# Routing by whole heads over two PSUM banks, in a cross-attention and expert-mixture kernel

### What is the reference?

```python
x = x + xattn(layernorm(x), ctx)      # x: 16 x 256 x 128, ctx: 16 x 64 x 128; 16 heads of 8; softmax over 64 keys
x = x + ffn(layernorm(x))

def ffn(x):                           # 8 heads; 32 keys on each of two sides, so 32 x 32 = 1024 experts
    x_norm = x * rsqrt(mean(x * x) + EPS) * norm_w
    q = (x_norm @ wq).reshape(B, T, 8, 2, 128)
    sim = einsum('bthpd,hkpd->pbthk', q, keys)
    s1, i1 = top_k(sim[0], 16);  s2, i2 = top_k(sim[1], 16)
    final_scores, pk = top_k(s1[:, None] + s2[None, :], 16)      # of 16 x 16 sums, for each head
    idx = take(i1 * 32 + i2, pk)
    hidden = gelu(x_norm . expert_down[idx]) * relu(final_scores)
    return sum over heads and kept experts of hidden * expert_up[idx]
```

### What was edited?

A tile-head is one product over two neighbouring banks (1024 columns): one `find_below` on ScalarE, one `add_kept` or `keep` behind it. The hidden values of a tile, too, are one product. GpSimd forms no pair sums; all 32 tile-heads go through TensorE, 11 of them drained by ScalarE and 21 by VectorE. The margin is subtracted from the candidates on GpSimd, so that the 16th best is itself the threshold, and VectorE's `set_cut` goes. `not_top` is read from PSUM. The attention scores are products of 32 rows each (4 heads), the key blocks shrink from 16 to 4 per batch, and VectorE shifts all scores. The residual is added by TensorE in PSUM, the second norm reads it there, and ScalarE copies it out. Two loads move to ScalarE's queue. `PLACES` and all orders are new (left out below).

```diff
-BELOW = -float(2 ** 40)
-TINY = 1e-37
+BELOW = -float(2 ** 70)
 MARGIN = float(2 ** -20)
-LOWEST = -3.0e38
...
-ACT_HEADS = ((1, 3, 7), (1, 4, 7), (2, 4, 6), (4,))
-
-POOL_HEADS = ((0, 6), (3,), (0,), (0,))
-DVE_HEADS = tuple(tuple(h for h in range(RH) if h not in a + p) for a, p in zip(ACT_HEADS, POOL_HEADS))
...
+ACT_HEADS = ((1, 4, 6), (1, 4, 6), (1, 4, 6), (1, 4))
...
-KEEP_WARM = {
-    ('scores', 0, 0): 2,
-}
...
+WIDTH = {"scores": 2, "pairs": 2, "lowered": 2, "hidden": 2}
...
-            def score(t, s):
...
+            def score(t):
+
+                ps = [claim("scores", t, s) for s in range(2)]
...
+                for n in range(2):
+                    for s in range(2):
+                        g = 2 * s + n
+                        rows = slice(g * GROUP_ROWS, (g + 1) * GROUP_ROWS)
+                        mm = pe.matmul(ps[s][:, n * BANK:n * BANK + GROUP * CTX], qT[rows, t, :],
+                                       k_blocks[rows, t // BATCH_TILES].rearrange("p h k -> p (h k)"),
+                                       start=True, stop=True)
+                        if n == 1:
+                            give(mm, "scores", t, s)
...
+                pe.matmul(ps[:, 0:D], attnT[:, t, :], woT, start=True, stop=False, skip_group_check=True)
+                pe.wait_ge(x_biased[t], 1)
+                give(pe.matmul(ps[:, 0:D], ident, x_bias[:, t, :], start=False, stop=True, skip_group_check=True),
+                     "proj", t)
...
-            def pair(t, s, h):
...
+            def pair(t, h):
+
+                ps = claim("pairs", t, h)
...
                 pe.wait_ge(spread_ready, 1)
...
-            def lower(t, s, h):
...
+                for s in range(2):
+                    mm = pe.matmul(ps[:, s * BANK:(s + 1) * BANK], simsT[:, t, h, :], spread[:, s * BANK:(s + 1) * BANK],
+                                   start=True, stop=False, skip_group_check=True)
+                give(mm, "pairs", t, h)
+
+            def lower(t, h):
+
+                b = PLACES["pairs", t, h]
+                masks[b // 2] += 1
+                pe.wait_ge(below_ready[b // 2], masks[b // 2])
+                for s in range(2):
+                    mm = pe.matmul(bank(b + s), below_ident[:], below[:, b // 2, s * BANK:(s + 1) * BANK],
+                                   start=False, stop=True, skip_group_check=True)
+                give(mm, "lowered", t, h)
...
+            def load():
+                act.dma_start(for_q[:], for_q_in).then_inc(for_q_loaded, 16)
+                act.dma_start(for_out[:], for_out_in).then_inc(for_out_loaded, 16)
...
+            def copy_x1(t):
+
+                p = product(act, "proj", t)
+                act.wait_ge(xn_ready[t], 1)
+                nc.scalar.activation(x1[:, t, :], p.ps[:, 0:D], ACT.Identity).then_inc(p.done, 1)
...
-            def find_below(t, s, h):
...
+            def gelu(t):
+                p = product(act, "hidden", t)
+                nc.scalar.activation(geluT[:, t].rearrange("p s e -> p (s e)"), p.ps[:], ACT.Gelu).then_inc(p.done, 1)
...
+            def find_below(t, h):
+
+                p = product(act, "pairs", t, h)
+                act.wait_ge(cut_ready[h // HALF_CHUNKS][t], h % HALF_CHUNKS + 1)
+                nc.scalar.activation(below[:, p.bank // 2, :], p.ps[:], ACT.Relu, scale=-1.0,
+                                     bias=best[:, t, h, TOP - 1:TOP]).then_inc(below_ready[p.bank // 2], 1)
...
-            def shift_copied(t, s):
...
+                k = step(nc.gpsimd.tensor_scalar(margin[:, t, hs], top_sim[:, t, hs], MARGIN, 1.0, ALU.mult, ALU.mult))
+                pool.wait_ge(pool_step, k)
+                k = step(nc.gpsimd.tensor_tensor(lists_low[:, t, hs], sorted8[:, t, hs],
+                                                 margin[:, t, hs].unsqueeze(2).unsqueeze(3).to_broadcast([P, n, 2, MAX8]),
+                                                 ALU.subtract))
                 side0, side1 = (sims[:, t, hs, s, :] for s in range(2))
-                top0, top1 = (sorted8[:, t, hs, s, 0:1].to_broadcast([P, n, NK]) for s in range(2))
+                top0, top1 = (lists_low[:, t, hs, s, 0:1].to_broadcast([P, n, NK]) for s in range(2))
+                pool.wait_ge(pool_step, k)
...
-            def pair_sums(t, n):
...
+            def norm_attended(t):
+                variance(1, t, product(dve, "proj", t).ps[:, 0:D])
...
-                normalise(1, t, x1, xn, xn_ready)
+                normalise(1, t, products["proj", t].ps[:, 0:D], xn, xn_ready)
...
-                    shape = [P, HEADS, CTX]
-                    nc.vector.scalar_tensor_tensor(k_blocks[:, b], p.ps[:, 0:CTX].unsqueeze(1).to_broadcast(shape), bk,
-                                                   head_mask.unsqueeze(2).to_broadcast(shape), ALU.add, ALU.mult)
+                shape = [P, GROUP, CTX]
+                nc.vector.scalar_tensor_tensor(k_blocks[:, b], p.ps[:, 0:CTX].unsqueeze(1).to_broadcast(shape), bk,
+                                               head_mask.unsqueeze(2).to_broadcast(shape), ALU.add, ALU.mult)
...
-            def residual(t):
...
-                nc.vector.tensor_tensor(not_top[:, t, hs, :], sims[:, t, hs, 0, :],
-                                        sorted8[:, t, hs, 0, 0:1].to_broadcast([P, RH // 2, NK]),
-                                        ALU.is_lt).then_inc(lists_sorted[q][t], 1)
+                p = products["sims", t]
+                ins = nc.vector.tensor_tensor(not_top[:, t, hs, :],
+                                              p.ps.rearrange("p (h s k) -> p h s k", h=RH, s=2)[:, hs, 0, :],
+                                              sorted8[:, t, hs, 0, 0:1].to_broadcast([P, RH // 2, NK]), ALU.is_lt)
+                sorted_halves[t] = sorted_halves.get(t, 0) + 1
+                if sorted_halves[t] == 2:
+                    ins.then_inc(p.done, 1)
+                nc.vector.tensor_reduce(top_sim[:, t, hs], sorted8[:, t, hs, :, 0], AX.X,
+                                        ALU.max).then_inc(lists_sorted[q][t], 1)
...
                     reached[t, h] = step(nc.vector.match_replace(cands_rest[:, h, :], best[:, t, h, 0:MAX8],
-                                                                 cands[:, t, h, :], LOWEST))
+                                                                 cands[:, t, h, :], 0.0))
...
-            def set_cut(t):
...
-            def keep_sums(t, n):
...
-            def add_kept(t, s, h):
...
+            def add_kept(t, h):
+
+                p = product(dve, "lowered", t, h)
+                total = kept_dve(t)
+                if t in summed:
+                    was_drained(dve, "lowered", t, summed[t])
                     ins = nc.vector.scalar_tensor_tensor(total, p.ps[:], 0.0, total, ALU.max, ALU.add)
                 else:
                     ins = nc.vector.tensor_scalar(total, p.ps[:], 0.0, None, ALU.max)
                 ins.then_inc(p.done, 1)
```

More of the change, by code:

```diff
@@ L22 @@
 HALF_HEADS = HEADS // 2
+GROUP = 4
+GROUP_ROWS = GROUP * DK
+GROUPS = HEADS // GROUP
 EPS = 1e-5
@@ L75 @@
 WARM_UPS = 7
-KEEP_WARM = {
-    ('scores', 0, 0): 2,
-}
+SLOTS = BANKS // 2
+WIDTH = {"scores": 2, "pairs": 2, "lowered": 2, "hidden": 2}
 PLACES = {}
[L83 to L97, removed]
@@ L98 @@
-PLACES.update({("hidden", t, s): b for t, of_t in enumerate(((6, 0), (1, 2), (4, 1), (1, 5)))
-               for s, b in enumerate(of_t)})
-PLACES.update({("pairs", t, s, h): b for t, of_t in enumerate((
[4 rows of a table removed]
[L105 to L108, removed]
+PLACES.update({("kv", *at): b for at, b in {
+    (0,): 0, (1,): 5}.items()})
@@ new lines @@
+PLACES["sim_w",] = 7
+PLACES.update({("y", *at): b for at, b in {
+    (0,): 2, (1,): 1, (2,): 6, (3,): 4}.items()})
+PLACES.update({("q", *at): b for at, b in {
+    (0,): 1, (1,): 3, (2,): 5, (3,): 2}.items()})
+PLACES.update({("scores", *at): b for at, b in {
+    (0, 0): 4, (0, 1): 6, (1, 0): 0, (1, 1): 2, (2, 0): 0, (2, 1): 4, (3, 0): 0, (3, 1): 2}.items()})
+PLACES.update({("probs", *at): b for at, b in {
+    (0, 0): 4, (0, 1): 6, (1, 0): 2, (1, 1): 6, (2, 0): 4, (2, 1): 4, (3, 0): 1, (3, 1): 4}.items()})
@@ new lines @@
+PLACES.update({("attn", *at): b for at, b in {
+    (0,): 4, (1,): 6, (2,): 7, (3,): 4}.items()})
+PLACES.update({("attnT", *at): b for at, b in {
+    (0,): 3, (1,): 5, (2,): 1, (3,): 1}.items()})
+PLACES.update({("proj", *at): b for at, b in {
+    (0,): 3, (1,): 6, (2,): 1, (3,): 5}.items()})
+PLACES.update({("norm", *at): b for at, b in {
+    (0,): 4, (1,): 0, (2,): 4, (3,): 4}.items()})
+PLACES.update({("sims", *at): b for at, b in {
+    (0,): 5, (1,): 0, (2,): 4, (3,): 4}.items()})
+PLACES.update({("simsT", *at): b for at, b in {
+    (0, 0): 1, (0, 1): 5, (1, 0): 5, (1, 1): 5, (2, 0): 0, (2, 1): 5, (3, 0): 2, (3, 1): 6}.items()})
@@ L109 @@
+PLACES.update({("hidden", *at): b for at, b in {
+    (0,): 0, (1,): 2, (2,): 4, (3,): 4}.items()})
+PLACES.update({("pairs", *at): b for at, b in {
[3 rows of a table added]
```

(112 more changed lines are left out.)

297 lines of the change are left out of this document (89 added, 208 removed), and 7 rows, old and new, of the table PLACES.

### What did one profiled run look like?

How to read it: one execution, slowest core, us unless ns; L and a number is a source line. 1 busy time by engine, 2 the same in 40 slices (tenths; PEclk the granted TensorE clock), 3 DMA queues, 4 the chain that set the end, 5 groups by cost and what they waited for, 6 DMA issues and landing times.

```text
span 111.4 us, 1961 instructions; the slowest of 8 cores (109.3 to 111.4 us)
## 1 busy us (share of the span) xinstructions
PE 95.0 (85%) x529; PEld 67.5 (61%) x529; DVE 90.2 (81%) x322; ACT 70.2 (63%) x133; POOL 70.8 (64%) x111
## 2 busy tenths in 40 slices
PE   5593999999999999699885868986999909999991
PEld 2161459966698986368462527652676605858991
DVE  0419933146899999999999998898999999979961
ACT  4050035458609869699948967489999926889300
POOL 1537203028689824599894989674999999467400
PEclk9999557999999999999999985599999997699999
DMA  3899970000000000000000000000000000000001
GB/s 70 132 264 298 303 275 3 0 6 0 3 0 0 6 0 0 3 3 0 0 3 0 0 6 0 0 0 0 0 0 26 0 6 0 3 24 0 0 10 37
DMA packets 2426, 4.12 MB, mean 37 GB/s; under 512 B 240, under 2 KB 1776, under 8 KB 2288
## 3 DMA queue, kind: packets, MB, share of 16 engines
q1 hardware_dynamic: 2416, 4.01, 13.0%
HBM read 3.75 MB, written 0.26 MB: 36 GB/s over the span
## 4 chain that ended last, share of the span: by engine, by line
DVE 44%; PE 37%; issue 8%; DMA 5%; ACT 2%; SPq 2%; ACTq 0%; DVEq 0%
PE bank L343 7%; PE bank L460 6%; DVE scores L909 5%; PE bank L417 5%; PE bank L431 5%; DVE sorted L859 5%; DVE cands_rest L875 5%; DMA x_in<-in_x 5%; DVE kept_more L898 4%; PE bank L312 4%; PE bank L425 4%; DVE not_top L863 3%; DVE best L872 3%; DVE best L879 3%; DVE scores L911 3%
## 5 line engine op out<-in xcount | busy, mean ns | idle before, releaser
L608 ACT ACTIVATE below<-bank,steep_cut 128x512 bf16<-128x512 f32 x54 | 35.0, 714 | 9.1 <-PE bank L417 4.8
L417 PE MATMUL bank<-spread,simsT 128*128 128x512 f32 x54 | 24.4, 524 | 4.1 <-DVE scores L909 2.9
L425 PE MATMUL bank<-below,below_ident 128*128 128x512 bf16 x54 | 19.9, 400 | 3.3 <-ACT below L608 3.1
L909 DVE SCALAR_TENSOR_TENSOR scores<-bank,scores 128x512 f32<-128x512 f32 x26 | 16.7, 682 | 0.6 <-PE bank L425 0.6
L742 POOL TENSOR_TENSOR probsT<-probsT,wqT 128x512 f32<-128x512 f32 x8 | 11.9, 1489 | 6.3 <-ACT probsT L615 3.2
L417 PEld LDWEIGHTS bank<-spread,simsT 128*128 128x128 f32 x54 | 10.6, 211 | 6.9 <-DVE scores L909 4.2
L425 PEld LDWEIGHTS bank<-below,below_ident 128*128 128x128 bf16 x54 | 5.1, 100 | 12.3 <-ACT below L608 9.4
L343 PE MATMUL bank<-k_blocks,qT 128*128 128x512 f32 x16 | 10.1, 728 | 1.9 <-DVE v_blocks L809 1.9
L672 POOL TENSOR_SCALAR var_eps<-mean_var 128x1 f32<-128x1 f32 x8 | 1.7, 214 | 14.2 <-DVE mean_var L779 14.0
L742 POOL TENSOR_TENSOR probsT<-probsT,kept_more 128x512 f32<-128x512 f32 x8 | 10.2, 1277 | 0.1
L460 PEld LDWEIGHTS bank<-up,geluT 128*128 128x128 f32 x64 | 9.2, 216 | 0.5
(11 more groups left out here) (92 smaller groups left out, 212.9 us busy)
## 6 DMA issues: line engine op xcount, KB each, us to landing
wqT<-in_wqT SPq DMA_DIRECT2D x1, 1024.0 KB, 8.7
spread_f<-in_spread SPq DMA_DIRECT2D x1, 512.0 KB, 9.8
downT<-in_downT SPq DMA_DIRECT2D x1, 512.0 KB, 11.1
up<-in_up SPq DMA_DIRECT2D x1, 512.0 KB, 11.8
x_in<-in_x SPq DMA_DIRECT2D x2, 128.0 KB, 3.7
keysT<-in_keysT SPq DMA_DIRECT2D x1, 256.0 KB, 5.7
out<-y_out SPq DMA_DIRECT2D x4, 64.0 KB, 1.6
for_out<-in_for_out SPq DMA_DIRECT2D x1, 192.0 KB, 4.7
```

Of the source, the lines that this page charges most:

```text
L417: give(pe.matmul(ps[:], simsT[:, t, h, :], spread[:, s * BANK:(s + 1) * BANK], start=True, stop=False, skip_group_check=True), "pairs", t, ...
L425: give(pe.matmul(banks[b][:], below_ident[:], below[:, b, :], start=False, stop=True, skip_group_check=True), "lowered", t, s, h)
L608: nc.scalar.activation(below[:, p.bank, :], p.ps[:], ACT.Relu, scale=-STEEP, bias=steep_cut[:, t, h:h + 1]).then_inc(below_ready[p.bank], 1)
L909: ins = nc.vector.scalar_tensor_tensor(total, p.ps[:], 0.0, total, ALU.max, ALU.add)
```

### What were the times without the change?

| | |
|---|---|
| time, median of 3 runs (lowest to highest) | 114.67 us (114.12 to 115.46) |
| span of the profiled execution, slowest core (all cores) | 111.4 us (109.3 to 111.4) |
| busy in that span: PE, DVE | 95.0 us (85%), 90.2 us (81%) |
| busy: POOL, ACT | 70.8 us (64%), 70.2 us (63%) |
| chain that ended last, shares | DVE 44%, PE 37%, issue 8%, DMA 5%, ACT 2% |
| mean granted TensorE clock, slowest core | 0.923 |

### What happened to the run time?

Run time went up by 3.4%.

The kernel takes 118.87 us (median of 4 runs, 118.74 to 122.37), where the kernel before, run beside it, takes 115.06 us (114.12 to 115.95): a ratio of 1.034, with a 95% interval of 1.028 to 1.040. It is slower. The ratio leaves out the run of 122.37 us, which fell in a slower state of the chip. A run's time is set by its slowest core and lies about 2 us above that core's span, so the spans of all eight cores are shown for each kernel.

A forecast was written before the change was run, and what follows sets the result against it. The prediction took VectorE to bound the routing, busy 69.3 of 72 us. From 114.7 us it took 7 off in the routing and 3 ahead of 30 us, giving 104.7, so 105 us, 8 in 10 between 99 and 111.

The forecast's parts named there:

- "I count 3 us" off ahead of 30 us: Early stage before 30 us: scores in row groups, smaller key blocks and two loads off the first queue save 3 us.
- The gain of the routing, 7 us arriving of 11 us taken off VectorE: Routing, 30 to 102 us: VectorE sheds some 11 us net, of which 7 us shorten the kernel.
- The 4 us set aside for TensorE and ScalarE: Routing: the part of VectorE's 11 us not counted as gain, as TensorE and ScalarE get more work.
- TensorE's "about 9 us more" for ten more halves: Routing: ten more halves through TensorE, at 0.52 and 0.40 us for two passes, add about 9 us.
- ScalarE's passes, "5 us more": Routing: ScalarE goes from 54 passes at 0.71 us to 32 at an estimated 1.25, 5 us more.
- VectorE's whole heads, put at 1.2 us: Routing: VectorE drains 21 whole heads at 1.2 us each instead of 34 halves at 0.68, 2 us more.
- The strongest way to the other side: Routing: only four heads in flight over two banks, engines wait for banks, giving 117 us; chance of slower 0.09.

### Why was the prediction wrong?

The main cause of the 118.87 us is TensorE's clock in the early stage. In the changed kernel it stays at 0.50 (1.2 GHz) from about 7 us to 25 us on two cores and to about 41 us on the others (on three of them by the durations of products, as no early clock record is left). TensorE is busy 10.0 of 10 us there and almost alone on the chain, so what it takes longer is lost: eight of the products that fold the keys into the query weights take 1.75 us on a cold core, and 0.98 us on a core at full clock. The routing (from the first product that forms pair sums) begins at 46.5 us on the slowest core, where the kernel before begins at 40.0; on a core of the same execution whose clock rose at 25 us it begins at 37.9, and that core ends 10 us earlier. With dummy products (of zeros, results unused) added in the early stage, and nothing taken away, seven of eight cores came from 107 to 117 us down to 101 to 105, and the time to 113.63 us. With the same dummies at more places in both kernels the changed one took 112.57 us and the old one 116.36. So with most of the clock loss gone the change is a gain of some 4 us; with none of it the gain may be larger, as the one core that kept the full clock throughout ended at 102.8 us and the quickest core of the old kernel with these dummies at 109.1.

Point by point:

- **The step that failed: "I count 3 us" off ahead of 30 us.** The prediction named score products in row groups with the same columns, smaller key blocks and moved loads; it put no price on any of them and left TensorE's clock out. The score products did become cheaper (a tile takes 1.24 us in row groups, and 3.78 us at full height at the same half clock). But the work that replaced them did not raise the clock. With the scores back at full height the clock was at 1.00 by 14 to 19 us, but fell again, and the time stayed at 118.13 us; with only the two dropped dummies back, five of eight cores reached it at 24 to 26 us, and the time stayed at 118.31. So the row groups have a part in the low clock; that the dropped dummies have one is likely but not clear of chance, and the new order of the early products was not tried alone, so its part stays open. Instead of -3 us the stage gave +6.5 on the slowest core. With the added dummies seven cores began the routing at 32 to 35 us, where the kernel before begins at 38 to 41: the forecast gain was there for cores that had the clock. It is some 3 to 4 us when the 2 us of TensorE's work that the new orders put behind that start are taken off.
- **The gain of the routing, 7 us arriving of 11 us taken off VectorE: mis-sized.** VectorE's relief was read rightly: 12.8 us less busy over the span. But from the first pair product to the end the eight cores took 70.1 us in the mean, for 70.9 before: 0.9 us less, and no more than some 3 at equal work. With 6 us of masking products left out on TensorE the quickest cores ended at the same 102.8 us, with ScalarE on the chain in their place (a fall of the clock there can hide up to 1.7 us). The 4 us set aside for TensorE and ScalarE were too few: ScalarE, busy 56.5 of 72 us before, is now at 9.7 to 9.9 of 10 us for 30 us on end.
- **TensorE's "about 9 us more" for ten more halves: not seen.** The pair and masking products, 64 of each, kept it busy 22.6 and 19.3 us on a core with all records, where 54 of each took 24.4 and 19.9; why each is shorter was not tried.
- **ScalarE's passes, "5 us more": none, and the sum was wrong.** It set 32 passes at an estimated 1.25 us (40 us) against a busy time of 35.0; against 54 times 714 ns (38.6 us) the same estimate gives 1.4 us more. Measured, 32 at 1.12 us kept ScalarE busy 34.7 us, where 54 at 0.71 did 35.0. VectorE's whole heads, put at 1.2 us, took 1.22.
- **The strongest way to the other side** named a time (117 us) close to what came, by a mechanism that did not: banks held longer by whole heads, so that engines wait in turn. The time is near by luck. From the first pair product to the end the mean fell by 0.9 us, and no core took over 70.7 us, where the longest took 71.6 before.

The Trainium skill, page "TensorE: Matmul & The Clock Gate", Part 1, says: "the default state is throttled, and activity releases the throttle." The trace agrees in that the clock of the changed kernel, 0.50 from the first record at about 7 us, rises later on every core with such a record. It differs from the plain reading: a TensorE that the profile calls fully busy (10.0 of 10 us from 20 to 30 us) stayed at 0.50.

### What carries over to other kernels?

When a change rewrites the early products on TensorE (shape, height, order, dummies), its first question is what clock they will run at: read the granted clock of every core, slice by slice, not only its mean on one. Time taken off one full engine arrives only up to the next: look for the second fullest engine in each stretch, not over the span. A time that the slowest of eight cores sets is changed most by what happens on the worst of them, so compare the spans of all cores before the times. And the start of a stage is a fair mark only when the same work lies ahead of it in both kernels.

### What did the runs show of the hardware?

- Products of 32 rows and 256 columns in four row groups ran at the same time: 32 of them, 708 ns each in the mean, kept TensorE busy 4.9 us, and a tile took 1.24 us at half clock, for 3.78 at full height. "TensorEngine Tiling (Array Packing)" in the Trainium skill, section "Theoretical Speedup", gives up to 4 times for 32 rows; here it was 3.0.
- A granted clock of 1.000 over a whole execution can mean that no record is left. Cores 0 and 7 of the changed kernel show it, yet the products that fold the keys take 401 ns in the median there, as on a core recorded at 0.50; at full clock the median is 276 ns.
- In the kernel before, too, the granted clock fell late: in the mean it was 0.58 to 0.80 from 60 to 70 us on all eight cores, while VectorE stayed busy 9.2 to 10.0 of these 10 us. The changed kernel was at 1.00 there. So a core's mean clock (0.923 before, 0.840 after on the slowest) does not tell what a fall costs; where it falls does.
